# Features of a block stored 44 apart; the products of rounded values and block scales moved from GpSimd to VectorE

## The chip, the cores and the metric

One core of a Trainium2 chip runs the whole kernel. The metric is the device time of one execution in microseconds; the median of the runs shown is 1865.27 us (1863.56 to 1868.07, 3 runs).

## The reference

`reference(x, txt, Wq, Wk, Wv, Wo, w_gate, w_up, w_down)` works on 16 batches. An image of 3 x 256 x 256 becomes 256 tokens of 256 features (Sobel gradients of each channel, their magnitude, summed over the channels); 512 text tokens follow, so a batch has 768 tokens. Then comes attention with one softmax over 768 keys, and a feed-forward part whose inputs and weights are rounded to a 4-bit grid in blocks of 16 features:

```python
h = concat([tok(x), txt], axis=1)
h = h + attn(layernorm(h), Wq, Wk, Wv, Wo)
h = h + ffn(layernorm(h), w_gate, w_up, w_down)

def fp4_quant_dequant(x):            # blocks of 16 along the last dim
    scale = max(max(abs(xb)) / 6.0, 1e-12)
    q = GRID[searchsorted(MID, abs(xb / scale))] * sign(xb) * scale
def ffn(x):                          # 256 -> 704 -> 256
    hidden = silu(fp4_linear(x, w_gate)) * fp4_linear(x, w_up)
    return fp4_linear(hidden, w_down)
```

The hidden vector of a token has 704 features, that is 44 blocks of 16.

## The kernel before, in words

The unit of work is a pair of token tiles (128 tokens on the partitions, t = 0 and 1); 16 batches of 3 pairs make N = 48 pairs. The work is a software pipeline written out by hand: slot J (with j = J mod 3) holds the attention of pair J, the second layer norm and input rounding of pair J-1, the gate and up products of pair J-3 and the hidden rounding and down product of pairs J-3 and J-4, beside the image work for a later batch. Every engine has its own function `slot`, and `run` calls it for J = -5 to 52; the middle of it is a hardware loop of six slots. The weights are rounded and turned in the slots J = -5 to 2 (`weight`). Each engine works strictly in its written order; semaphores tie them together.

The hidden rounding of tile t of pair f runs like this, and it is what the change touches:

- ScalarE writes silu of the gate product into `gated` in halves of 352 features (L471), VectorE multiplies by the up product (`gate`, L979).
- VectorE takes the largest magnitude of each block (`hidden_max`, which calls `block_max`, L828), then 44 scales (`block_scales`, L834 and L836) and their reciprocals (L992).
- GpSimd multiplies the 704 values by the reciprocal scales into `ffn_v` (`ffn_arg_of`, through `times_blocks`, L348). I call this the arg product.
- VectorE meanwhile computes the row scale (`row_scales`: L999, L1001, L1002, and the two parts of the block scales, a rounded one and its rest, L1004 and L1006).
- VectorE rounds to the grid in 16 bits, in five instructions of 704 columns (L843, L847, L852, L856, L860).
- GpSimd multiplies the rounded values by the two parts of the scales (`ffn_value_of`, two instructions at L348) into `hq`, which lies in the memory of `ffn_v`. I call these the value products.
- TensorE turns `hq` (`turn_hq`, L678), ScalarE copies it out, TensorE does the down product, VectorE adds the residual (`finish`, L1016).

On VectorE, the rounding of t = 1 (pair J-4) stands near the start of slot J, followed by the row maximum of the second score tile (`row_max(1)`, L966), then the lower part of xqT (L865) and the layer norm statistics (L1069, L939). The rounding of t = 0 (pair J-3) stands at its end, followed by `residual(J, 0, 0)` (L973); the next slot begins with `gate(J-4, 1, 1)`. On GpSimd, behind the arg product of t = 0 in a slot stands the large image operation of that slot (L415, L417 or L424).

## Time and profile before

| what | value |
|---|---|
| runs | 1863.56, 1865.27 (median), 1868.07 us |
| span of the profiled execution | 1867.3 us, 2.0 us over the median and inside the spread of the runs |
| VectorE busy | 1631.2 us, 87% of the span |
| TensorE busy | 1416.8 us, 76% |
| GpSimd busy | 885.5 us, 47% |
| ScalarE busy | 847.1 us, 45% |
| mean granted TensorE clock | 0.895 |

The profiled execution has no time of its own beside its span; of the three runs the highest is 0.8 us longer than the span. Busy time is time inside instructions; on VectorE that includes time in which an instruction has been issued but does not move. The columns of a line of the trace are: start, duration, engine, line, operation, output<-input, and in brackets the idle time before it with what ended it.

### The profile page before, as it was taken

Reading aid. Unit: us, or ns where it says so; the run is one execution under the profiler, and the core shown is the slowest. Engines: PE = TensorE matmul, PEld = TensorE weight load, DVE = VectorE, ACT = ScalarE, POOL = GpSimd, SP = SyncE. Lnnn points to the kernel's source line nnn. Section 1 sums busy time; section 2 is a strip of 40 time slices with the busy share of each in tenths; the row PEclk is TensorE's granted clock in tenths of the full one; section 3 lists DMA queues with packets and bytes.
Section 4 is the critical chain, followed back from the end, with each engine's and each line's share of the span. In section 5 each row is a group of like instructions: output and inputs, shape, how many; then the busy total and the mean of one; then the engine's idle time right before and its main releaser. Section 6 shows DMA issues by size and latency. Waiting matters only on the chain.

```text
span 1867.3 us, 30718 instructions
## 1 busy us (share of the span) xinstructions
PE 1416.8 (76%) x10450; PEld 1023.6 (55%) x10450; DVE 1631.2 (87%) x3871; ACT 847.1 (45%) x1095; POOL 885.5 (47%) x608
## 2 busy tenths in 40 slices
PE   1236577788778788878778787878778887889975
PEld 1114355556556566556556565556556655667653
DVE  0675779999999999999999999899999999998876
ACT  0214254545536364545536354545536454555421
POOL 1443534554545554454544555455554545454433
PEclk6557789989999999989989999989999899999998
DMA  2010010101001010101001010101001010000000
GB/s 83 34 51 25 6 38 14 38 20 37 21 19 46 12 43 21 37 22 36 22 19 46 12 42 22 37 21 36 24 18 47 12 40 24 12 12 13 6 12 17
DMA packets 33093, 51.35 MB, mean 28 GB/s; under 512 B 1670, under 2 KB 16294, under 8 KB 32934
## 3 DMA queue, kind: packets, MB, share of 16 engines
q1 hardware_dynamic: 32934, 49.26, 7.9%
q8 instruction: 97, 1.59, 0.4%
q14 instruction: 62, 0.51, 0.1%
HBM read 36.67 MB, written 12.58 MB: 26 GB/s over the span
## 4 chain that ended last, share of the span: by engine, by line
DVE 48%; issue 25%; PE 16%; ACT 4%; POOL 4%; DMA 2%; DVEq 1%; SPq 0%; POOLq 0%; ACTq 0%
DVE ffn_s_hi L1004 8%; PE gu L542 6%; PE energy L542 5%; DVE gated L979 4%; DVE ffn_s L828 4%; PE rows L542 4%; DVE prob L966 2%; DMA img<-in_x_dram 2%; DVE stats L1120 2%; DVE xn L1030 2%; DVE yT L865 2%; POOL rstd L386 2%; DVE stats L1069 1%; DVE ffn_r L856 1%; DVE ffn_r L843 1%
## 5 line engine op out<-in xcount | busy, mean ns | idle before, releaser
L542 PE MATMUL gu<-gT,xqT 128*128 128x352 f16 x1152 | 229.6, 341 | 218.7 <-DVE gated L979 218.1
L471 ACT ACTIVATE gated<-gu,w_size 128x352 f32<-128x352 f32 x192 | 106.3, 554 | 526.8 <-PE gu L542 522.7
L348 POOL TENSOR_TENSOR ffn_v<-ffn_r,ffn_s_hi 128x704 f16<-128x704 bf16 x96 | 131.9, 1374 | 363.2 <-DVE ffn_r L860 363.2
L542 PEld LDWEIGHTS gu<-gT,xqT 128*128 128x128 f16 x1152 | 110.3, 103 | 293.9 <-DVE gated L979 236.4
L542 PE MATMUL energy<-xnT,yT 128*128 128x512 f16 (+1 forms) x1152 | 233.1, 358 | 14.6 <-issue 7.3
L542 PE MATMUL gu<-uT,xqT 128*128 128x352 f16 x1152 | 241.8, 354 | 0.0
L542 PE MATMUL rows<-vo,probT 128*128 128x256 f16 x1728 | 217.5, 283 | 9.3 <-DVE vo L865 9.3
L542 PE MATMUL rows<-dT,hqT 128*128 128x256 f16 x1728 | 208.1, 276 | 17.1 <-DVE yT L865 12.3
L542 PEld LDWEIGHTS rows<-vo,probT 128*128 128x128 f16 x1728 | 176.4, 102 | 43.9 <-DVE vo L865 10.7
L542 PEld LDWEIGHTS rows<-dT,hqT 128*128 128x128 f16 x1728 | 168.8, 99 | 47.7 <-DVE yT L865 19.2
L458 ACT CAST probT<-turn 128x768 f16<-128x768 f32 x192 | 152.9, 796 | 81.9 <-PE turn L552 75.7
L348 POOL TENSOR_TENSOR ffn_v<-gated,ffn_s 128x704 f32<-128x704 f32 x96 | 133.2, 1387 | 114.4 <-DVE ffn_s L992 114.4
L542 PEld LDWEIGHTS energy<-xnT,yT 128*128 128x128 f16 x1152 | 119.2, 106 | 121.1 <-issue 43.2
L542 PEld LDWEIGHTS gu<-uT,xqT 128*128 128x128 f16 x1152 | 125.7, 109 | 81.0
L463 ACT ACTIVATE prob<-prob,negmax 128x768 f32<-128x768 f32 x96 | 89.6, 934 | 153.4 <-DVE prob L966 153.1
L1004 DVE TENSOR_SCALAR ffn_s_hi<-ffn_s,row_s 128x44 bf16<-128x44 f32 x96 | 159.2, 1658 | 0.0
L458 ACT COPY hqT<-turn 128x1536 f16<-128x1536 f16 x96 | 137.5, 1432 | 43.9 <-PE turn L678 42.4
L979 DVE SCALAR_TENSOR_TENSOR gated<-gu,w_size,gated 128x352 f32<-128x352 f32 x192 | 111.1, 579 | 51.5 <-ACT gated L471 39.6
L348 POOL TENSOR_TENSOR ffn_v<-ffn_r,ffn_s 128x704 f16<-128x704 bf16 x96 | 133.3, 1388 | 0.0
L966 DVE TENSOR_SCALAR_CACHE_REDUCE prob<-energy,neg_qk 128x768 f32<-128x768 f32 x96 | 93.6, 975 | 23.4 <-PE energy L542 23.3
L348 POOL TENSOR_TENSOR pair_v<-pair_r,pair_s 128x512 f32<-128x512 bf16 x48 | 55.2, 1150 | 114.9 <-DVE pair_r L860 114.9
L678 PE MATMUL turn<-ident,ffn_v 128*128 128x128 f16 x1152 | 81.9, 220 | 31.6 <-DVE xnT L865 21.6
(138 smaller groups left out, 2996.5 us busy)
## 6 DMA issues: line engine op xcount, KB each, us to landing
img<-in_x_dram SPq DMA_DIRECT2D x16, 768.0 KB
out_dram<-res SPq DMA_DIRECT2D x48, 256.0 KB, 2.1
img<-in_x_dram SPq DMA_DIRECT2D x32, 381.0 KB
h<-in_txt_dram SPq DMA_DIRECT2D x32, 256.0 KB, 2.7
w_in<-in_L_ffn_w_gate_dram SPq DMA_DIRECT2D x1, 704.0 KB
w_in<-in_L_ffn_w_up_dram SPq DMA_DIRECT2D x1, 704.0 KB
w_in<-in_L_ffn_w_down_dram SPq DMA_DIRECT2D x1, 704.0 KB
w_in<-in_L_attn_Wq_dram SPq DMA_DIRECT2D x1, 256.0 KB, 2.8
```

The lines of the kernel that those rows point to most:

```text
L348: return nc.gpsimd.tensor_tensor(o.rearrange("p (n k) -> p n k", k=BLK), a.rearrange("p (n k) -> p n k", k=BLK), s.unsqueeze(2).broadcast_ ...
L386: nc.gpsimd.tensor_tensor(rstd2[:], var2[:, 3], half_pow[:], ALU.pow).then_inc(ln2_rstd, 1)
L458: nc.scalar.copy(dst, src).then_inc(done, 1)
L463: nc.scalar.activation(prob[:, t, :], prob[:, t, :], ACT.Exp, bias=negmax[:, t:t + 1], scale=-1.0, accum_out=rowsum[:, t:t + 1]).then_inc( ...
L471: nc.scalar.activation(gated[:, t, a * HALF:(a + 1) * HALF], gu[:, 0, 0:HALF], ACT.Silu, scale=w_size[:, 2, 0:1]).then_inc(silu_ready, 1)
L542: return nc.tensor.matmul(o, l, r, start=first, stop=last)
L678: last = nc.tensor.matmul(turn16[:, q, c * P:(c + 1) * P], hq[:, t, q, at:at + P], ident16[:], start=c == 0, stop=True, is_transpose=True, ...
L828: return tick(nc.vector.tensor_reduce(s, src.rearrange("p (n k) -> p n k", k=BLK), AX.X, ALU.max, apply_absolute_value=True))
L865: nc.vector.tensor_tensor(dst, src, hi, ALU.subtract).then_inc(done, 1)
L966: nc.vector.tensor_scalar(prob[:, t, :], energy_flat, neg_qk[:, 0:1], None, ALU.mult, ALU.min, accum_out=negmax[:, t:t + 1]).then_inc(max_ ...
L979: nc.vector.scalar_tensor_tensor(g, gu[:, 1, 0:HALF], w_size[:, 3, 0:1], g, ALU.mult, ALU.mult)\
L1004: high = tick(nc.vector.tensor_scalar(ffn_s_hi[:, t], s[:, 1], row_s[:, t, 1:2], None, ALU.mult))
```

## The change

A feature's place in the hidden vector changes: feature k of block n is stored at column 44k + n instead of 16n + k, so that the 16 features of a block lie 44 columns apart and the 44 block scales line up with 44 neighbouring columns. The weights gT, uT and dT are written in that order while they are turned (ScalarE and VectorE in two halves each; the GpSimd product of the down weights in two parts). The value products move to VectorE (new function `products`), with the rest of the block scales now in 16 bits (`ffn_s_lo`), two instructions of 704 columns for each tile, each with its scales repeated 16 times over the outer dimension. The arg product stays on GpSimd and reads its scales in the same way. The arg product gets a wait for the turn of the pair before it. `block_max` reads the hidden values with a step of 44 columns inside a block. The diff (without the declarations of `ffn_rounded`, which goes):

```diff
--- before.py
+++ after.py
@@ -116,8 +116,9 @@
         ffn_v = sb("ffn_v", [P, 2, INNER])
         hq = ffn_v[:, :, :].bitcast(F16).rearrange("p t (q n) -> p t q n", q=2)
         ffn_r = sb("ffn_r", [P, 3, INNER], BF16)
-        ffn_s = sb("ffn_s", [P, 2, 5, FBLK])
+        ffn_s = sb("ffn_s", [P, 2, 4, FBLK])
         ffn_s_hi = sb("ffn_s_hi", [P, 2, FBLK], BF16)
+        ffn_s_lo = sb("ffn_s_lo", [P, 2, FBLK], F16)
         row_s = sb("row_s", [P, 2, 2])
         down_s = sb("down_s", [P, 2])
         hqT = sb("hqT", [P, 2, KC, P], F16)
...
@@ -268,6 +268,22 @@
 
         WEIGHTS = ((WROWS, WGRP * D), (WROWS, WGRP * D), (P, KT * INNER))
         TURN_A = 3
+
+        def half_of(v, a):
+
+            return by_block(v)[:, a * (FBLK // 2):(a + 1) * (FBLK // 2), :]
+
+        def blocks_of(v):
+
+            return v.rearrange("p (n k) -> p n k", k=BLK)
+
+        def by_block(v):
+
+            return v.rearrange("p (k n) -> p n k", k=BLK)
+
+        def over_blocks(s):
+
+            return s.unsqueeze(1).broadcast_to([s.shape[0], BLK, s.shape[-1]])
 
         block = ctx.enter_context(nc.Block())
 
...
@@ -357,16 +373,23 @@
                     times_blocks(w, w, s[:, 3]).then_inc(w_arg, 1)
                 if what == "round":
                     pool.wait_ge(w_rounded, n + 1)
-                    times_blocks(w, wr[0:parts, 0, 0:cols], s[:, 1]).then_inc(w_quantised, 1)
+                    if n < 2:
+                        times_blocks(w, wr[0:parts, 0, 0:cols], s[:, 1]).then_inc(w_quantised, 1)
+                    else:
+                        for m in range(KT):
+                            f = slice(m * INNER, (m + 1) * INNER)
+                            last = nc.gpsimd.tensor_tensor(
+                                by_block(w[:, f]), wr[:, 0, f].rearrange("p (n k) -> p n k", k=BLK),
+                                s[:, 1, m * FBLK:(m + 1) * FBLK].unsqueeze(2).broadcast_to([P, FBLK, BLK]), ALU.mult)
+                        last.then_inc(w_quantised, 1)
 
             def ffn_arg_of(f, t):
                 pool.wait_ge(ffn_scaled, 2 * f + t + 1)
-                times_blocks(ffn_v[:, t], gated[:, t], ffn_s[:, t, 3]).then_inc(ffn_arg, 1)
-
-            def ffn_value_of(f, t):
-                pool.wait_ge(ffn_rounded, 2 * f + t + 1)
-                times_blocks(hq[:, t, 0], ffn_r[:, 2], ffn_s_hi[:, t]).then_inc(ffn_quantised, 1)
-                times_blocks(hq[:, t, 1], ffn_r[:, 2], ffn_s[:, t, 4]).then_inc(ffn_quantised, 1)
+                if there(f, -1):
+                    pool.wait_ge(hq_turned, 2 * (f - 1) + t + 1)
+                nc.gpsimd.tensor_tensor(ffn_v[:, t].rearrange("p (k n) -> p k n", k=BLK),
+                                        gated[:, t].rearrange("p (k n) -> p k n", k=BLK),
+                                        over_blocks(ffn_s[:, t, 3]), ALU.mult).then_inc(ffn_arg, 1)
 
             def slot(J, b, j, par):
                 if there(J, -4):
...
@@ -379,8 +402,6 @@
                     pool.wait_ge(channel_sum, 2 * (b + 1) + 1)
                     nc.gpsimd.tensor_tensor(grad[:, 0, 0], grad[:, 0, 0], grad[:, 0, 2], ALU.add)\
                         .then_inc(channel_sum, 1)
-                if there(J, -4):
-                    ffn_value_of(J - 4, 1)
                 if there(J, -1):
                     pool.wait_ge(ln2_var, J - 1 + 1)
                     nc.gpsimd.tensor_tensor(rstd2[:], var2[:, 3], half_pow[:], ALU.pow).then_inc(ln2_rstd, 1)
...
@@ -423,9 +444,6 @@
                         pool.wait_ge(image_tokens, bs)
                     nc.gpsimd.tensor_tensor(grad[:, 0], smooth[:, :, :, 2:PADW], smooth[:, :, :, 0:D],
                                             ALU.subtract).then_inc(grad_x, 1)
-                if there(J, -3):
-                    ffn_value_of(J - 3, 0)
-
             run(pool, slot, weight)
 
 
...
@@ -447,8 +465,9 @@
                     for k in range(KT):
                         act.wait_ge(w_turned, TURN_A + n * KT + k + 1)
                         if n < 2:
-                            nc.scalar.copy((gT, uT)[n][:, 0, k].rearrange("p (a b) -> p a b", a=2),
-                                           turn[:, :, 0:HALF]).then_inc(w_hi, 1)
+                            for a in range(2):
+                                last = nc.scalar.copy(half_of((gT, uT)[n][:, 0, k], a), blocks_of(turn[:, a, 0:HALF]))
+                            last.then_inc(w_hi, 1)
                         else:
                             nc.scalar.copy(dT[:, 0, :, k * P:(k + 1) * P],
                                            turn_flat.rearrange("p (c n) -> p c n", c=KC)).then_inc(w_hi, 1)
...
@@ -825,8 +844,7 @@
                 dve.wait_ge(vec_step, step_now() if mark is None else mark)
 
             def block_max(src, s):
-                return tick(nc.vector.tensor_reduce(s, src.rearrange("p (n k) -> p n k", k=BLK), AX.X, ALU.max,
-                                                    apply_absolute_value=True))
+                return tick(nc.vector.tensor_reduce(s, src, AX.X, ALU.max, apply_absolute_value=True))
 
             def block_scales(s, mark):
 
...
@@ -904,7 +922,7 @@
                 w, s, r = wbuf[0:parts, 0:cols], wscale[0:parts, :, 0:cols // BLK], wr[0:parts, :, 0:cols]
                 if what == "scale":
                     dve.wait_ge(ffn_w_loaded, 16 * (n + 1))
-                    mark = block_max(w, s[:, 0])
+                    mark = block_max(blocks_of(w), s[:, 0])
                     settle(mark)
                     tick(nc.vector.tensor_reduce(wmax[0:parts, 0:1], s[:, 0], AX.X, ALU.max))
                     settle()
...
@@ -923,8 +941,11 @@
                         at = TURN_A + n * KT + k + 1
                         if n < 2:
                             w2 = (gT, uT)[n]
-                            lo_part(w2[:, 1, k].rearrange("p (a b) -> p a b", a=2), turn[:, :, 0:HALF],
-                                    w2[:, 0, k].rearrange("p (a b) -> p a b", a=2), w_hi, at, w_lo)
+                            dve.wait_ge(w_hi, at)
+                            for a in range(2):
+                                last = nc.vector.tensor_tensor(half_of(w2[:, 1, k], a), blocks_of(turn[:, a, 0:HALF]),
+                                                               half_of(w2[:, 0, k], a), ALU.subtract)
+                            last.then_inc(w_lo, 1)
                         else:
                             lo_part(dT[:, 1, :, k * P:(k + 1) * P], turn_flat.rearrange("p (c n) -> p c n", c=KC),
                                     dT[:, 0, :, k * P:(k + 1) * P], w_hi, at, w_lo)
...
@@ -981,7 +1002,7 @@
 
                 def hidden_max(f, t):
                     dve.wait_ge(gated_ready, 4 * f + 2 * t + 2)
-                    return block_max(gated[:, t], ffn_s[:, t, 0])
+                    return block_max(by_block(gated[:, t]), ffn_s[:, t, 0])
 
                 def hidden_scales(f, t, mark):
 
...
@@ -1003,8 +1024,16 @@
                     settle(inverse)
                     high = tick(nc.vector.tensor_scalar(ffn_s_hi[:, t], s[:, 1], row_s[:, t, 1:2], None, ALU.mult))
                     settle(high)
-                    tick(nc.vector.scalar_tensor_tensor(s[:, 4], s[:, 1], row_s[:, t, 1:2], ffn_s_hi[:, t],
+                    tick(nc.vector.scalar_tensor_tensor(ffn_s_lo[:, t], s[:, 1], row_s[:, t, 1:2], ffn_s_hi[:, t],
                                                         ALU.mult, ALU.subtract))
+
+                def products(f, t, mark):
+
+                    settle(mark)
+                    q = ffn_r[:, 2].rearrange("p (k n) -> p k n", k=BLK)
+                    for part, s in enumerate((ffn_s_hi[:, t], ffn_s_lo[:, t])):
+                        nc.vector.tensor_tensor(hq[:, t, part].rearrange("p (k n) -> p k n", k=BLK), q,
+                                                over_blocks(s), ALU.mult).then_inc(ffn_quantised, 1)
 
                 def finish(f, t, bank):
 
...
@@ -1047,7 +1076,6 @@
 
                 if old:
                     dve.wait_ge(ffn_arg, 2 * (J - 4) + 2)
-                    dve.wait_ge(ffn_quantised, 4 * (J - 4) + 2)
                     mark = upper_half(ffn_v[:, 1], ffn_r)
                     mark = exponent(ffn_r, mark)
                     mark = rounding_constant(ffn_r, mark)
...
@@ -1056,9 +1084,11 @@
                 if old:
                     mark = add_constant(ffn_r, mark)
                 if old:
-                    grid_value(ffn_r, mark).then_inc(ffn_rounded, 1)
+                    mark = tick(grid_value(ffn_r, mark))
                 if att:
                     row_max(1)
+                if old:
+                    products(J - 4, 1, mark)
                 if there(J, -2):
                     q = (j - 2) % PAIRS
                     lo_part(xqT[:, q, 1].rearrange("p a k t -> p (a k t)"), turn[:, 0, :],
...
@@ -1087,7 +1117,7 @@
                                                             ALU.subtract, ALU.mult))
                 if prev:
                     settle(mark)
-                    mark = block_max(pair_x[:], pair_s[:, 0])
+                    mark = block_max(blocks_of(pair_x[:]), pair_s[:, 0])
                 if att:
 
                     dve.wait_ge(exp_ready, 2 * J + 2)
...
@@ -1178,8 +1208,6 @@
                 if ffn:
                     gate(J - 3, 1, 0)
                     dve.wait_ge(ffn_arg, 2 * (J - 3) + 1)
-                    if old:
-                        dve.wait_ge(ffn_quantised, 4 * (J - 4) + 4)
                     mark = upper_half(ffn_v[:, 0], ffn_r)
                     mark = exponent(ffn_r, mark)
                 if old:
...
@@ -1187,11 +1215,13 @@
                 if ffn:
                     mark = rounding_constant(ffn_r, mark)
                     mark = add_constant(ffn_r, mark)
-                    grid_value(ffn_r, mark).then_inc(ffn_rounded, 1)
+                    mark = tick(grid_value(ffn_r, mark))
                 if att:
                     residual(J, 0, 0)
-
-            STEPS_TURN = 316
+                if ffn:
+                    products(J - 3, 0, mark)
+
+            STEPS_TURN = 328
 
             def around(turn_no):
                 if turn_no is None:
```

## Rows read from the trace of the kernel before

**Rows 1.** The page: the span, and busy time, share, instructions of each engine.
```profile
span 1867.3 us, 30718 instructions
PE 1416.8 (76%) x10450; PEld 1023.6 (55%) x10450; DVE 1631.2 (87%) x3871; ACT 847.1 (45%) x1095; POOL 885.5 (47%) x608
```

**Rows 2.** Busy time in a stretch: us; PE, PEld, DVE, ACT, POOL; clock, DMA, GB/s.
```profile
260.00:1020.00 760.00, 618.02 (x4658) 448.72 (x4659) 715.15 (x1698) 380.58 (x490) 388.08 (x268) 0.93 0.09 28
```

**Rows 3.** Instructions of VectorE by line and shape: busy us, mean ns, idle before.
```profile
L1004 DVE TENSOR_SCALAR ffn_s_hi<-ffn_s,row_s 128x44 bf16<-128x44 f32 x96 | 159.2, 1658 | 0.0
...
L966 DVE TENSOR_SCALAR_CACHE_REDUCE prob<-energy,neg_qk 128x768 f32<-128x768 f32 x96 | 93.6, 975 | 23.4 <-PE energy L542 23.3
...
L828 DVE TENSOR_REDUCE ffn_s<-gated 128x44 f32<-128x704 f32 x96 | 85.1, 886 | 3.3
...
L860 DVE TENSOR_TENSOR ffn_r<-ffn_r 128x704 bf16<-128x704 bf16 x96 | 50.4, 525 | 3.3
...
L834 DVE TENSOR_SCALAR ffn_s<-ffn_s 128x44 f32<-128x44 f32 x96 | 37.5, 391 | 3.3
...
L939 DVE TENSOR_TENSOR var<-stats 128x2 f32<-128x2 f32 x96 | 33.3, 346 | 3.3
...
L828 DVE TENSOR_REDUCE pair_s<-pair_x 128x32 f32<-128x512 f32 x48 | 32.9, 686 | 1.7
```

**Rows 4.** Instructions of VectorE in order of time, around the start of a slot.
```profile
902.37 0.52 DVE L860 TENSOR_TENSOR ffn_r<-ffn_r 128x704 bf16<-128x704 bf16 x1
902.82 0.48 DVE L973 SCALAR_TENSOR_TENSOR h<-rows,rinv,h 128x256 f32<-128x256 f32 x1
...
904.74 1.00 DVE L834 TENSOR_SCALAR ffn_s<-ffn_s 128x44 f32<-128x44 f32 x1
905.66 0.17 DVE L836 TENSOR_SCALAR ffn_s<-ffn_s 128x44 f32<-128x44 f32 x1
...
915.12 0.58 DVE L939 TENSOR_TENSOR var<-stats 128x2 f32<-128x2 f32 x1
```

**Rows 5.** Instructions of GpSimd in order of time, the same stretch.
```profile
904.31 1.39 POOL L348 TENSOR_TENSOR ffn_v<-ffn_r,ffn_s 128x704 f16<-128x704 bf16 x1
906.28 1.39 POOL L348 TENSOR_TENSOR ffn_v<-gated,ffn_s 128x704 f32<-128x704 f32 x1 [0.58 <-DVE ffn_s L992]
...
914.29 1.39 POOL L348 TENSOR_TENSOR ffn_v<-ffn_r,ffn_s 128x704 f16<-128x704 bf16 x1
...
933.10 3.43 POOL L417 TENSOR_TENSOR vdiff<-img 128x1536 f32<-128x1536 f32 x1
```

**Rows 6.** What VectorE waited for between 300 and 1700 us: total, times, longest.
```profile
DVE gated L979 <- ACT gated L471: 18.6, 27, 1.4
...
DVE prob L966 <- PE energy L542: 3.2, 4, 1.1
```

**Rows 7.** Instructions of GpSimd by line and shape: busy us, mean ns, idle before.
```profile
L348 POOL TENSOR_TENSOR ffn_v<-gated,ffn_s 128x704 f32<-128x704 f32 x96 | 133.2, 1387 | 114.4 <-DVE ffn_s L992 114.4
...
L402 POOL TENSOR_TENSOR vsum<-img 128x1536 f32<-128x1536 f32 x16 | 55.6, 3473 | 41.2 <-DMA img<-in_x_dram 41.2
...
L406 POOL TENSOR_TENSOR hsum<-vdiff 128x1536 f32<-128x1536 f32 x16 | 44.8, 2798 | 0.0
...
L377 POOL TENSOR_TENSOR grad<-grad 128x512 f32<-128x512 f32 x16 | 20.3, 1271 | 1.6 <-ACT grad L534 1.6
...
L348 POOL TENSOR_TENSOR w_in<-w_in,wscale 88x2048 f32<-88x2048 f32 x2 | 7.4, 3676 | 11.1 <-DVE wscale L915 11.1
...
L348 POOL TENSOR_TENSOR w_in<-w_in,wscale 128x1408 f32<-128x1408 f32 x1 | 2.6, 2587 | 3.3 <-DVE wscale L915 3.3
```

**Rows 8.** Line 1002: duration ns min/median/max, first and last start.
```profile
L1002 DVE TENSOR_TENSOR down_s<-row_s,w_size x96: 140/1306/1315, 263.4 to 1852.0; 128x1 f32<-128x1 f32 x96
```

**Rows 9.** Who waited for whom over the whole span: total, times, longest.
```profile
PE turn L678 <- POOL ffn_v L348: 9.9, 8, 2.4
```

**Rows 10.** Instructions of ScalarE by line and shape: the copies of turned weights.
```profile
L450 ACT CAST gT<-turn 128x704 f16<-128x704 f32 x2 | 1.5, 746 | 19.4 <-PE turn L552 19.4
```

More of the change, by code:

```diff
@@ L217, in early_fusion_kernel @@
         ffn_arg = sem("ffn_arg")
-        ffn_rounded = sem("ffn_rounded")
         ffn_quantised = sem("ffn_quantised")
```

## The prediction

> **What bounds the kernel now.** I read the page first: VectorE is busy for 87% of the span, TensorE for 76%, GpSimd for 47% [rows 1]. The average hides the shape, so next the stretches: between 260 and 1020 us, in the steady loop, VectorE is busy for 715.15 of 760 us, 94% [rows 2]. A slot's length there is the sum of what VectorE does in its written order. Then the groups by line, to see what that busy time is made of. The costliest line of VectorE is one that touches 44 columns and takes 1658 ns in the mean [rows 3]: it is not working, it is held. The timeline says by what: L834 starts at 904.74 and ends only when the second value product of GpSimd (904.31, 1.39 us) is over [rows 4, 5]. L1002 is 140 ns at its shortest and 1306 at its median, and stands beside the arg product of 1387 ns [rows 7, 8]. So a VectorE instruction of some kinds stands still while GpSimd works, and that counts as busy. What is gained by taking work from GpSimd is such holds, and only those; what it costs is VectorE time, which is the bound.
>
> **Part 1, the value products on VectorE.** The nearest row is L860: two 16-bit inputs, a 16-bit output, 704 columns, 525 ns [rows 3]; and what follows it starts 0.45 us after it (902.37 to 902.82) [rows 4]. The new ones have the same types in size and the same innermost step of 1; only the scales' row is read again 16 times. I take 0.45 us each, so 0.9 us for a tile's two. There are 192 of them: 86 us of VectorE time added. The upper bound is one column a cycle: L828 takes 686 ns for 512 columns and 886 ns for 704 [rows 3], hence 1.04 ns a column and 153 ns fixed, and 0.36 us more for each product. Below 0.45 nothing speaks, since no two-input row of VectorE is faster for 704 columns.
>
> **Part 2, what this takes away.** (a) The hold of L834 by the value products of t = 0: its mean is 391 ns where its successor L836 takes 170 for the same 44 columns; against 0.185 us that is 96 x 0.206 = 19.7 us [rows 3, 4]. (b) The gate at a slot's start waits at times for ScalarE, 18.6 us in the steady part, and the row maximum behind it for TensorE, 3.2 us [rows 6]. The new products of t = 0 stand before that gate and fill these waits. (a) and (b) make 41.5 us against 48 x 0.9 = 43 us of added products of t = 0: I take a net cost of 2 us. In the slot at 902 it is 0.9 - 0.82 = 0.08 us. (c) L939 behind the value products of t = 1: 0.58 us at 915.12, held until 914.29 + 1.39 = 915.68 [rows 4, 5]; in the mean 346 ns where half of them are not held, so 96 x (0.346 - 0.16) = 17.9 us [rows 3]. (d) L966 is 975 ns in the mean and 0.92 where GpSimd is idle: 5.3 us [rows 3]. The products of t = 1 cost 48 x 0.9 = 43 us, so with (c) and (d) their net is 20 us. Nothing waits in their place: xqT and the statistics behind them are ready.
>
> **Part 3, what stays.** The great hold, L1004 with 159.2 us [rows 3], is not from the value products. In a slot with image work the arg product of t = 0 ends, L1002 gets through, and the image operation that stands next on GpSimd (L417 at 933.10, 3.43 us [rows 5]) takes hold before L1004 does. The change leaves that order alone, so I give it nothing.
>
> **Part 4, the arg product.** It stays on GpSimd, but with scales that step with every column instead of once in 16. The trace has both kinds. With scales fixed over 16 columns: 2587 ns for 1408 columns and 3676 for 2048, so 1.70 ns a column and 0.19 us fixed, which gives the 1387 ns for 704 [rows 7]. With two inputs that both step: L377 takes 1271 ns for 512 and L402 3473 for 1536, 2.15 ns a column [rows 7], while L406, also with both stepping but reading two places 8 bytes apart, takes 2798, which is again 1.70. The new arg product reads two unrelated tensors, so I take the row of L402 and L377: 0.17 + 704 x 2.15 = 1.68 us, 0.29 more. The bounds are 0 and 0.29 more; a gain isn't excluded, since the rows of 44 are fewer than the rows of 16, but 1.70 holds for rows of 16 and of 256 alike. Nothing hides it: L1002 waits for the end of the arg product in both tiles, at 906.28 + 1.39 = 907.67 as at its median [rows 5, 8]. Some 90 of 96 are exposed (at the loop's end there is slack): 26 us. The new wait of the arg product for the turn of the pair before asks for work that TensorE does a slot earlier; free. If it were late, the channel sums and the layer norm's power behind it on GpSimd would wait too.
>
> **Part 5, the block maximum.** L828 reads 704 columns and now steps by 44 columns (176 bytes) from one value to the next. No instruction of VectorE in this trace reads so. From below: 886 ns as now, 1.04 ns a column, that is one value a cycle whatever the address. From above: half that rate, 0.73 us more, 96 times, 70 us on the bound. I take the lower end, since the rows of L828 show a rate that the engine's cycle sets. A rule speaks against it: the Trainium skill, "SBUF — State Buffer", section Specifications (TRN2), says that lines are 16 bytes and that an access needs at least two hits in a line for full bandwidth; by that rule each value here costs a new line, and the sum would come out as rival B's. No row of before shows it.
>
> **Part 6, the ends.** Weights: the ScalarE copies of 746 ns [rows 10] become two each, and so do the subtractions on VectorE, with the fixed part paid again, and their outputs are strided; four times some 0.5 us, 2 us. In the last slots, without attention, TensorE waits for the value products, up to 2.4 us at a time [rows 9]. There they come 1.7 us sooner (0.9 behind L860 instead of 2.8), three times: 5 us less.
>
> **The sum.** 2 + 20 + 26 + 2 - 5 = +45 us on a span of 1867.3, hence 1912; the runs' median is 2.0 below the span, so 1910 us, 2.4% slower. The holds freed pay half of the products' price, the waits filled a quarter.
>
> **Rivals.** (A) The arg product keeps its 1.39 us: the sum is 19 us, 1884. For it: L406 and the broadcast forms run at 1.70. Against: L402, L377 and L417 [rows 5, 7], all ordinary pairs of inputs, run at 2.1 or more. (B) The block maximum runs at half rate: 70 us on either, 1954 or 1980. It decides as soon as a step of 176 bytes costs a second cycle. (C) The products run at one column a cycle: 192 x 0.36 = 69 us, 1979. Against it are L860's 525 ns and the equal sizes of the types. (D) Faster: the arg product gets shorter, as its 16 rows of 44 take the place of 44 rows of 16. From the 19 us of (A) it is no slower than before at 0.21 us less, 1.18 us each; at 1.0 us the time is 1884 - 35 = 1849. The price of rows of 16 and of 256 being alike speaks against it. (E) No change to be measured: the holds freed are worth more than I count, because TensorE, which waits for the gates, gives some back; there the products of t = 1 would have to be free, and (A) hold: 1865.
>
> **How the numbers follow.** Forecast 0.31; A 0.25; B 0.28 in its two forms; C 0.05; D 0.06; E 0.05. A difference of 0.2% (about 4 us) is what a measurement of this kernel can tell from no change. The range takes the forecast, A with some 8 us to its low side, and B with its higher form: 1876 to 1984; it leaves out D, E and a little of the others, 0.18 in all. Slower by over 0.2%: 0.87; within 0.2%: 0.06; faster by over 0.2%: 0.07.
>
> **What would show it.** In the profile after: 192 products of 704 columns on VectorE at 525 ns (C: 886); L834 at 0.19 and L939 at 0.16 in the mean; L828 at 886 ns (B: 1620); the arg product at 1.68 us (A: 1.39), and L1002 at a median of 1.6; L1004 still at some 160 us; VectorE near 95% in the loop. The prediction is wrong if L1004's holds go, if the steady loop stops being VectorE's, or if the block maximum or the products run at another rate.

## The result and the profile after

The changed kernel takes 1978.09 us in the median (1976.14 to 1985.94, 4 runs), the kernel before 1865.8 in the same comparison: a ratio of 1.0607, 95% interval 1.0578 to 1.0636. It is 112 us slower, where 45 us slower was forecast. The span of its profiled execution is 1977.9 us, 110.6 over that of before.

The page of the changed kernel, its span and busy times, beside [rows 1]:

```profile
span 1977.9 us, 30798 instructions
PE 1452.2 (73%) x10450; PEld 1034.5 (52%) x10450; DVE 1765.0 (89%) x4067; ACT 859.4 (43%) x1099; POOL 652.1 (33%) x417
```

A stretch of its steady loop (us; busy PE, PEld, DVE, ACT, POOL; granted clock, DMA share, GB/s), beside [rows 2]:

```profile
260.00:1020.00 760.00, 596.98 (x4399) 428.97 (x4396) 726.14 (x1695) 362.14 (x468) 266.06 (x171) 0.92 0.08 27
```

GpSimd lost 233 us of work and VectorE gained 134; VectorE is now busy for 726.14 of 760 us, 96%, and remains the bound. Where its time went is in its groups by line and shape (busy us, mean ns, idle before), beside [rows 3]:

```profile
L1025 DVE TENSOR_SCALAR ffn_s_hi<-ffn_s,row_s 128x44 bf16<-128x44 f32 x96 | 147.7, 1539 | 0.0
L847 DVE TENSOR_REDUCE ffn_s<-gated 128x44 f32<-128x704 f32 x96 | 139.1, 1449 | 3.3
...
L1023 DVE TENSOR_TENSOR down_s<-row_s,w_size 128x1 f32<-128x1 f32 x96 | 105.6, 1100 | 0.0
L987 DVE TENSOR_SCALAR_CACHE_REDUCE prob<-energy,neg_qk 128x768 f32<-128x768 f32 x96 | 93.3, 972 | 19.9 <-PE energy L561 19.9
...
L1027 DVE SCALAR_TENSOR_TENSOR ffn_s_lo<-ffn_s,row_s,ffn_s_hi 128x44 f16<-128x44 f32 x96 | 58.9, 613 | 3.4
...
L1035 DVE TENSOR_TENSOR ffn_v<-ffn_r,ffn_s_hi 128x704 f16<-128x704 bf16 x96 | 49.8, 519 | 0.2
L1035 DVE TENSOR_TENSOR ffn_v<-ffn_r,ffn_s_lo 128x704 f16<-128x704 bf16 x96 | 49.8, 519 | 0.0
```

The two products (L1035) take 519 ns each. The block maximum (L847, before L828 with 886 ns) takes 1449 ns: 54 us more in all, the largest single item. L1023 is the L1002 of before. The mean granted TensorE clock was 0.878 here and 0.895 before, but TensorE is not what cost the time: the row maximum (L987, before L966), which waits for it, had 19.9 us of idle time in front of it, less than the 23.4 of before. GpSimd's arg product, beside [rows 7]:

```profile
L390 POOL TENSOR_TENSOR ffn_v<-gated,ffn_s 128x704 f32<-128x704 f32 x96 | 161.0, 1677 | 528.1 <-DVE ffn_s L1013 528.1
```

The start of a slot in order of time, beside [rows 4], shows the products and the maximum. L1035 stands where VectorE used to run on into the gate, the maximum takes 1.45 us, and L852 behind it (L834 before, 1.00 us at that place) is free at 0.19:

```profile
922.82 0.48 DVE L994 SCALAR_TENSOR_TENSOR h<-rows,rinv,h 128x256 f32<-128x256 f32 x1
923.22 0.52 DVE L1035 TENSOR_TENSOR ffn_v<-ffn_r,ffn_s_hi 128x704 f16<-128x704 bf16 x1
923.65 0.52 DVE L1035 TENSOR_TENSOR ffn_v<-ffn_r,ffn_s_lo 128x704 f16<-128x704 bf16 x1
...
925.33 1.45 DVE L847 TENSOR_REDUCE ffn_s<-gated 128x44 f32<-128x704 f32 x1
926.81 0.19 DVE L852 TENSOR_SCALAR ffn_s<-ffn_s 128x44 f32<-128x44 f32 x1
```

A third item stands in the first 300 us, the writing of the turned gate weights (ScalarE's copy, VectorE's subtraction), beside [rows 10]:

```profile
L946 DVE TENSOR_TENSOR gT<-turn,gT 128x352 f16<-128x352 f32 x4 | 6.7, 1856 | 4.9 <-ACT gT L469 4.9
L469 ACT CAST gT<-turn 128x352 f16<-128x352 f32 x4 | 6.6, 1909 | 19.3 <-PE turn L571 19.3
```

Half the columns take two and a half times as long: 1909 ns for 352 against 746 for 704.

### The profile page after: what moved, and what is told of

It reads as the page before. It is cut to its first block, busy times and chain, and to the rows that moved or that the text cites. A ratio compares the mean times of both kernels' runs of the same rounds, so it can differ in the third digit from the quotient of the medians.

```text
span 1977.9 us, 30798 instructions
## 1 busy us (share of the span) xinstructions
PE 1452.2 (73%) x10450; PEld 1034.5 (52%) x10450; DVE 1765.0 (89%) x4067; ACT 859.4 (43%) x1099; POOL 652.1 (33%) x417
## 4 chain that ended last, share of the span: by engine, by line
DVE 58%; issue 25%; PE 9%; POOL 3%; ACT 2%; DMA 2%; DVEq 1%; SPq 0%; ACTq 0%
DVE ffn_s_hi L1025 7%; DVE ffn_s L847 7%; PE gu L561 5%; DVE gated L1000 4%; DVE ffn_v L1035 3%; DVE xn L1059 2%; DMA img<-in_x_dram 2%; DVE prob L987 2%; DVE down_s L1023 2%; DVE ffn_r L874 2%; DVE ffn_r L861 2%; PE rows L561 2%; POOL rstd L407 2%; DVE stats L1099 2%; DVE stats L1150 2%
## 5 line engine op out<-in xcount | busy, mean ns | idle before, releaser
L561 PE MATMUL gu<-gT,xqT 128*128 128x352 f16 x1152 | 236.0, 348 | 267.8 <-DVE gated L1000 267.5
L390 POOL TENSOR_TENSOR ffn_v<-gated,ffn_s 128x704 f32<-128x704 f32 x96 | 161.0, 1677 | 528.1 <-DVE ffn_s L1013 528.1
L561 PE MATMUL energy<-xnT,yT 128*128 128x512 f16 (+1 forms) x1152 | 241.6, 366 | 20.5 <-DVE prob L987 8.4
L561 PE MATMUL gu<-uT,xqT 128*128 128x352 f16 x1152 | 247.4, 360 | 0.0
L407 POOL TENSOR_TENSOR rstd<-var,half_pow 128x2 f32<-128x2 f32 x48 | 33.5, 699 | 385.1 <-DVE var L977 385.1
L1025 DVE TENSOR_SCALAR ffn_s_hi<-ffn_s,row_s 128x44 bf16<-128x44 f32 x96 | 147.7, 1539 | 0.0
L847 DVE TENSOR_REDUCE ffn_s<-gated 128x44 f32<-128x704 f32 x96 | 139.1, 1449 | 3.3
L987 DVE TENSOR_SCALAR_CACHE_REDUCE prob<-energy,neg_qk 128x768 f32<-128x768 f32 x96 | 93.3, 972 | 19.9 <-PE energy L561 19.9
L697 PEld LDWEIGHTS turn<-ident,ffn_v 128*128 128x128 f16 x1152 | 70.8, 100 | 70.4 <-DVE xnT L883 55.2
```

What stands on the lines that cost most here:

```text
L390: nc.gpsimd.tensor_tensor(ffn_v[:, t].rearrange("p (k n) -> p k n", k=BLK), gated[:, t].rearrange("p (k n) -> p k n", k=BLK), over_blocks( ...
L407: nc.gpsimd.tensor_tensor(rstd2[:], var2[:, 3], half_pow[:], ALU.pow).then_inc(ln2_rstd, 1)
L561: return nc.tensor.matmul(o, l, r, start=first, stop=last)
L697: last = nc.tensor.matmul(turn16[:, q, c * P:(c + 1) * P], hq[:, t, q, at:at + P], ident16[:], start=c == 0, stop=True, is_transpose=True, ...
L847: return tick(nc.vector.tensor_reduce(s, src, AX.X, ALU.max, apply_absolute_value=True))
L987: nc.vector.tensor_scalar(prob[:, t, :], energy_flat, neg_qk[:, 0:1], None, ALU.mult, ALU.min, accum_out=negmax[:, t:t + 1]).then_inc(max_ ...
```

## The experiments

**Three prices, one at a time, and what is left.** The theory is that each of these items lies on VectorE's path, so that the prices add; the rival that something else, TensorE or ScalarE or the holds, takes the place of whatever is removed. First the block maximum over neighbours:

```diff
-                    return block_max(by_block(gated[:, t]), ffn_s[:, t, 0])
+                    return block_max(blocks_of(gated[:, t]), ffn_s[:, t, 0])
```

> The changed kernel, but the block maximum of the hidden values reads 16 neighbouring columns for each of its 44 outputs instead of 16 columns that lie 44 apart. That gives the maxima of other groups of features than the scales belong to; every instruction, type and size stays. Theory (the step is the price, and it lies on the bound): the reduction falls from 1449 to 886 ns, 96 x 0.56 = 54 us less, 1924 us. Rival (the added products or a wait behind them set the time, and TensorE or ScalarE is the next limit): the reduction may get shorter, but less than half of it comes back, over 1950 us.

Measured: 1922.39 us, 1.0308 of before (1.0271 to 1.0345). Against the changed kernel's 1.0607 that is 0.0299, 56 us. The reduction of this kernel is back:

```profile
L847 DVE TENSOR_REDUCE ffn_s<-gated 128x44 f32<-128x704 f32 x96 | 85.1, 886 | 3.3
```

All of it came back; the rival falls for this term. Next the arg product:

```diff
-                nc.gpsimd.tensor_tensor(ffn_v[:, t].rearrange("p (k n) -> p k n", k=BLK),
-                                        gated[:, t].rearrange("p (k n) -> p k n", k=BLK),
-                                        over_blocks(ffn_s[:, t, 3]), ALU.mult).then_inc(ffn_arg, 1)
+                times_blocks(ffn_v[:, t], gated[:, t], ffn_s[:, t, 3]).then_inc(ffn_arg, 1)
```

> The changed kernel, but the arg product on GpSimd takes each scale for 16 neighbouring columns, as before the change, so values are multiplied by scales of other blocks; all else stays. Theory: it takes 1387 ns again instead of 1677, the instruction that takes the row scale times the down weights' size waits 0.29 us less in each of some 90 tiles, 26 us less, 1952 us. Rival: the arg product is hidden behind something that is as late, the wait moves to the instruction behind it, under 8 us less, over 1970 us.

Measured: 1948.96 us, 1.0454 (1.0420 to 1.0487), so 0.0153 or 29 us less than the changed kernel. Its arg product, and the instruction that waits for the end of it (1100 ns in the changed kernel):

```profile
L1021 DVE TENSOR_TENSOR down_s<-row_s,w_size 128x1 f32<-128x1 f32 x96 | 79.6, 829 | 0.0
...
L364 POOL TENSOR_TENSOR ffn_v<-gated,ffn_s 128x704 f32<-128x704 f32 x96 | 133.1, 1386 | 528.9 <-DVE ffn_s L1011 506.4 <-PE turn L695 22.6
```

0.29 us less on GpSimd, 0.27 less on VectorE: nothing hides it. Then the weights, where the two halves with `half_of` give way to one copy and one subtraction in the plain order:

```diff
-                            for a in range(2):
-                                last = nc.scalar.copy(half_of((gT, uT)[n][:, 0, k], a), blocks_of(turn[:, a, 0:HALF]))
-                            last.then_inc(w_hi, 1)
+                            nc.scalar.copy((gT, uT)[n][:, 0, k].rearrange("p (a b) -> p a b", a=2),
+                                           turn[:, :, 0:HALF]).then_inc(w_hi, 1)
```

> The changed kernel, but the gate and up weights are stored in their own order, with neighbouring columns written one after the other (one copy on ScalarE, one subtraction on VectorE for each), while the down weights stay as the change has them; so the down product pairs features with weights of others. Theory: 16 instructions of 1.9 us become 8 of 0.75 and 0.89 us, all of it on the way in the first 260 us, 12 us less and nothing in the loop, 1966 us. Rival: the weights are ready early enough, no difference, 1978 us.

Measured: 1966.64 us, 1.0546 (1.0504 to 1.0588): 0.0061 or 11 us less. The size is the least certain of the three, since this interval and the changed kernel's overlap a little; the rows of this kernel have the old prices again:

```profile
L882 DVE TENSOR_TENSOR gT<-turn,gT 128x704 f16<-128x704 f32 x2 | 1.8, 883 | 2.3 <-ACT gT L468 2.3
L468 ACT CAST gT<-turn 128x704 f16<-128x704 f32 x2 | 1.5, 746 | 20.1 <-PE turn L570 20.1
```

The three together:

> The three edits of the other kernels of this call together, with what each gets wrong: block maxima over neighbours, arg product with scales fixed over 16 columns, gate and up weights in their own order. What is left of the change is the two products on VectorE at two columns a cycle and their removal from GpSimd. Theory (the prices add): 1978 - 54 - 26 - 12 = 1886 us, 20 us over the kernel before, which is the price that was forecast for moving the products. Rival (the move itself costs its full 86 us of VectorE time, since the holds freed come back elsewhere): 1930 us or more.

Measured: 1879.06 us, 1.0077 (1.0047 to 1.0107), 14 us over its kernel before. So 14 + 56 + 29 + 11 = 110 us of the 112. What is left is the move of the products, with two small things that came with it (the spread order of the down weights and the arg product's new wait); the rows of this kernel show what it lifted, where L849 is the L834 and L954 the L939 of [rows 3]:

```profile
L849 DVE TENSOR_SCALAR ffn_s<-ffn_s 128x44 f32<-128x44 f32 x96 | 17.9, 186 | 3.3
...
L954 DVE TENSOR_TENSOR var<-stats 128x2 f32<-128x2 f32 x96 | 15.8, 164 | 3.3
```

391 and 346 ns have become 186 and 164: 37 us of holds are gone, and the products that lifted them cost some 86. The other part of the price came back as idle time that the products fill: by the pages VectorE is busy for 1675.1 of 1876.9 us here and for 1631.2 of 1867.3 before, so 34 us less idle. 86 - 37 - 34 = 15 us, about the 14 measured.

**The move undone, and the move without the new layout.** In the next kernel the products are on GpSimd again, in the new layout:

```diff
+            def ffn_value_of(f, t):
+                pool.wait_ge(ffn_rounded, 2 * f + t + 1)
+                for q, s in enumerate((ffn_s_hi[:, t], ffn_s_lo[:, t])):
+                    nc.gpsimd.tensor_tensor(hq[:, t, q].rearrange("p (k n) -> p k n", k=BLK),
+                                            ffn_r[:, 2].rearrange("p (k n) -> p k n", k=BLK),
+                                            over_blocks(s), ALU.mult).then_inc(ffn_quantised, 1)
...
-                if old:
-                    products(J - 4, 1, mark)
```

> The changed kernel in its new layout, but the products of rounded values and block scales are made on GpSimd again, at their old places, with the scales stepping with every column; the result is the reference's. Theory (each hold ends with the GpSimd instruction, each of which is 0.29 us longer in this layout): against the changed kernel VectorE loses 86 us of products and gets back the holds of 20 and 18 us and the idle time of 20 us, each grown by the longer products (0.6 us for a pair of them in 96 tiles, at most 50 us): between 1960 and 1995 us, with 1975 as the middle. Rival (the moved products are what made the change slow): 1900 us or less.

Measured: 1966.68 us, 1.0557 (1.0520 to 1.0594). The layout alone, without the move, costs 5.6%; the move adds 0.5% to that. The intervals of this and of the changed kernel (1.0578 to 1.0636) overlap a little, so of the move here only its smallness is shown. Its products on GpSimd take 1450 and 1452 ns, less than the 1677 that I had taken for them (0.29 us over their old time):

```profile
L398 POOL TENSOR_TENSOR ffn_v<-ffn_r,ffn_s_lo 128x704 f16<-128x704 bf16 x96 | 139.3, 1452 | 0.0
L398 POOL TENSOR_TENSOR ffn_v<-ffn_r,ffn_s_hi 128x704 f16<-128x704 bf16 x96 | 139.2, 1450 | 355.2 <-DVE ffn_r L891 355.2
...
L973 DVE TENSOR_TENSOR var<-stats 128x2 f32<-128x2 f32 x96 | 41.6, 434 | 3.3
...
L865 DVE TENSOR_SCALAR ffn_s<-ffn_s 128x44 f32<-128x44 f32 x96 | 21.4, 222 | 3.3
```

The time came out in the expected range, but not by the expected parts. The hold of L973 (L939 before) came back, 434 ns against 164; that of L865 (L834 before) hardly did, 222 ns against 186, since the longer reduction in front of it covers the GpSimd instruction that held it and is not held itself (in one slot it runs from 919.88 for 1.46 us, GpSimd's product from 919.83 for 1.46). In its place VectorE's idle time (span less busy time) went from 212.9 to 253.2 us.

The opposite case: old layout throughout, products on VectorE, each scale read 16 times in a row:

```diff
         def over_blocks(s):
-            return s.unsqueeze(1).broadcast_to([s.shape[0], BLK, s.shape[-1]])
+            return s.unsqueeze(2).broadcast_to([s.shape[0], s.shape[-1], BLK])
         def by_block(v):
-            return v.rearrange("p (k n) -> p n k", k=BLK)
+            return v.rearrange("p (n k) -> p n k", k=BLK)
```

> The changed kernel with the old layout of features everywhere (blocks of 16 neighbours), the products still on VectorE with 16-bit scales, but each scale now read 16 times in a row. The result is the reference's. Theory: the reduction is back at 886 ns, the arg product at 1387, the weights at their old price; the products run at one column a cycle, 886 ns instead of 519, 0.36 us more in each of 192: 1886 + 69 = 1955 us. Rival (a scale that stands still still allows two columns a cycle): 1886 us.

Measured: 1937.14 us, 1.0401 (1.0366 to 1.0436). The products run at one column a cycle, since the scale stands still for 16 columns:

```profile
L1035 DVE TENSOR_TENSOR ffn_v<-ffn_r,ffn_s_hi 128x704 f16<-128x704 bf16 x96 | 84.9, 884 | 0.2
L1035 DVE TENSOR_TENSOR ffn_v<-ffn_r,ffn_s_lo 128x704 f16<-128x704 bf16 x96 | 84.8, 884 | 0.0
```

884 ns against 519 is 70 us in 192 instructions; the kernel is 58 us over the one with all three edits, since 12 us of it fill VectorE's idle time (189.7 us of the span here, 201.8 there), most of it waits of the gates. So the layout does what it is for, it saves those 58 us; it costs 96 elsewhere.

**What a step costs.** Two kernels with other steps measure the disputed price by itself. The block maximum of t = 0 and t = 1, in the first with 2 and 4 columns between the values:

```diff
-                    return block_max(by_block(gated[:, t]), ffn_s[:, t, 0])
+                    if t:
+                        return tick(nc.vector.tensor_reduce(
+                            ffn_s[:, 1, 0].rearrange("p (m s) -> p m s", s=4),
+                            gated[:, 1].rearrange("p (m k s) -> p m s k", k=BLK, s=4), AX.X, ALU.max,
+                            apply_absolute_value=True))
```

> The changed kernel with other steps between the 16 values of a block, as a measurement of what a step costs: the block maximum of t = 0 reads columns 2 apart (8 bytes), that of t = 1 columns 4 apart (16 bytes), instead of 44 apart; the gate weights are written 2 columns apart (4 bytes), the up weights 11 apart (22 bytes), two halves each. The maxima and the weights then belong to other features. Theory (the price comes with the distance of successive values, from some distance below 176 bytes on): 886 ns at 8 bytes and between 886 and 1450 at 16. Rival (any step other than one column costs it, since the price lies in the order, not in the distance): 1450 ns for both. For the weights, the same with 0.5 and 1.9 us for 352 columns.

> The same with longer steps: block maximum of t = 0 with columns 11 apart (44 bytes), of t = 1 with columns 22 apart (88 bytes); gate weights one after the other but still in two halves (352 columns), up weights 22 apart (44 bytes). The maxima and the weights belong to other features. Theory (one price beyond some distance): 1450 ns at both steps, up weights 1.9 us, gate weights 0.5 us on ScalarE. Rival (the price grows with the distance): under 1300 ns at 44 bytes.

Measured (duration ns min/median/max of the line, L1022 is t = 0 and L1018 is t = 1), first with 2 and 4 columns, one run, 1944.74 us:

```profile
L1018 DVE TENSOR_REDUCE ffn_s<-gated x48: 1403/1420/1486, 280.6 to 1925.6; 128x44 f32<-128x704 f32 x48
L1022 DVE TENSOR_REDUCE ffn_s<-gated x48: 885/886/887, 269.0 to 1917.2; 128x44 f32<-128x704 f32 x48
```

then with 11 and 22 columns, one run, 1971.39 us:

```profile
L1018 DVE TENSOR_REDUCE ffn_s<-gated x48: 1620/1623/1629, 279.6 to 1952.5; 128x44 f32<-128x704 f32 x48
L1022 DVE TENSOR_REDUCE ffn_s<-gated x48: 1384/1399/1427, 267.0 to 1943.6; 128x44 f32<-128x704 f32 x48
```

A step of 8 bytes is free, one of 16 bytes costs 0.53 us, about as much as the 0.56 at 176, and beyond that it stays between 1399 and 1623 ns, not in order of the distance. The rule that I had set against the forecast, the Trainium skill's two hits in a 16-byte line ("SBUF — State Buffer", section Specifications (TRN2)), agrees with these four numbers: two fp32 values 8 bytes apart share a line, 16 bytes apart they don't. Any other limit between 8 and 16 bytes would fit them as well, since no step between was tried, and why 88 bytes cost more than 44 or 176 stays open. The writes of the weights in the same two kernels, ScalarE's copies of 352 columns of 16 bits, with gate and up weights 2 and 11 columns apart, and then 1 and 22:

```profile
L477 ACT CAST uT<-turn 128x352 f16<-128x352 f32 x4 | 6.5, 1880 | 5.1 <-PE turn L581 5.1
...
L477 ACT CAST gT<-turn 128x352 f16<-128x352 f32 x4 | 1.9, 551 | 19.5 <-PE turn L581 19.5
```

```profile
L477 ACT CAST uT<-turn 128x352 f16<-128x352 f32 x4 | 6.6, 1896 | 4.9 <-PE turn L581 4.9
...
L477 ACT CAST gT<-turn 128x352 f16<-128x352 f32 x4 | 1.6, 455 | 20.1 <-PE turn L581 20.1
```

455 ns side by side, 551 at 4 bytes, 1880 at 22 bytes, 1896 at 44 and 1909 at 88. Where between 4 and 22 bytes the price sets in wasn't tried, nor why a write costs more than a read.

**A version without long steps on VectorE.** The hidden values keep their old order; GpSimd's arg product puts them 44 apart as it writes.

```diff
+                nc.gpsimd.tensor_tensor(by_block(ffn_v[:, t]), blocks_of(gated[:, t]),
+                                        ffn_s[:, t, 3].unsqueeze(2).broadcast_to([P, FBLK, BLK]), ALU.mult)\
+                    .then_inc(ffn_arg, 1)
```

> A version of the change with the reference's result that reads nothing with a long step on VectorE: the hidden values and the gate and up weights stay in their old order; the arg product on GpSimd reads them so, with each scale fixed over 16 columns, and writes its 704 results 44 columns apart, so that only the rounding and the products on VectorE, and the down weights, have the new order. Theory: block maximum 886 ns, weights at their old price, arg product 1.61 us, as the down weights' product with such an output took in the changed kernel: 1879 us of the three edits together plus 92 x 0.22 = 20, 1899 us, still slower than the kernel before. Rival (GpSimd's spread writes cost as much as ScalarE's): over 3 us for the arg product and over 2000 us.

Measured: 1882.29 us, 1.0090 (1.0069 to 1.0112), 17 us over its kernel before, where 34 were forecast. The arg product with spread writes takes 1505 ns, not 1.61 us:

```profile
L390 POOL TENSOR_TENSOR ffn_v<-gated,ffn_s 128x704 f32<-128x704 f32 x96 | 144.5, 1505 | 469.8 <-DVE ffn_s L1009 469.8
```

Even its 0.12 us over the 1387 ns of before hardly reach VectorE. The three lines that it and the image operation behind it hold take 80.3 + 142.4 + 59.6 = 282 us here (L1019, L1021, L1023) and 284 in the kernel with the three edits. In the timeline the next GpSimd instruction starts 1.37 us after the arg product, where it started 1.34 us after it in that kernel, and the hold of L1019 ends with that start and not with the recorded end:

```profile
905.77 1.51 POOL L390 TENSOR_TENSOR ffn_v<-gated,ffn_s 128x704 f32<-128x704 f32 x1 [1.26 <-DVE ffn_s L1009]
907.14 3.42 POOL L436 TENSOR_TENSOR grad<-grad 128x1536 f32<-128x1536 f32 x1
...
905.87 1.31 DVE L1019 TENSOR_TENSOR down_s<-row_s,w_size 128x1 f32<-128x1 f32 x1
907.10 3.50 DVE L1021 TENSOR_SCALAR ffn_s_hi<-ffn_s,row_s 128x44 bf16<-128x44 f32 x1
```

This version computes the same as the change, and is still slower than the kernel before.

**Is the mechanism of the holds right?** The same reading of the profile says which of GpSimd's work is dear: the image operations, which take GpSimd 2.8 to 3.5 us each and hold VectorE for most of that (L1004: 3495 ns at the longest, 232 at the shortest), where VectorE does such an operation in some 1.8. So they were moved instead, in the kernel before (one of the five shown):

```diff
-                    nc.gpsimd.tensor_tensor(vdiff[:, :, :, 1:D + 1], img[:, :, 2:4, :], img[:, :, 0:2, :],
-                                            ALU.subtract).then_inc(vdiff_ready, 1)
...
+                    nc.vector.tensor_tensor(vdiff[:, :, :, 1:D + 1], img[:, :, 2:4, :], img[:, :, 0:2, :],
+                                            ALU.subtract).then_inc(vdiff_ready, 1)
```

> The kernel before, with the five image operations of 1536 columns of each batch moved from GpSimd to VectorE, at the places where VectorE used their results or was held by them; the result is the reference's. Theory (VectorE is the bound, and what GpSimd costs it is the time that it holds VectorE's instructions): the holds of 3.25, 3.25 and 2.6 us before the rounded scales and of 3.1 and 2.4 us before the pair's exponents go, 14.6 us a batch, for five instructions of 1.75 us that start 1.67 apart, 8.3 us: 6.3 x 16 = 100 us less than the kernel before, 1765 us. Rival (GpSimd's work really runs beside VectorE's, and the holds would only move to other instructions): 5 x 1.67 x 16 = 134 us added with little in return, 1900 us or more.

Measured: 1776.80 us, 0.9535 (0.9504 to 0.9566), 85 us faster than the kernel before, so the rival falls. The hold of L1004 (L978 here, 1658 ns before) is mostly gone, and that of the pair's exponents (L847 before, L821 here) altogether; the first row is of the kernel before:

```profile
L847 DVE TENSOR_SCALAR pair_r<-pair_r 128x512 uint16<-128x512 uint16 x48 | 91.6, 1908 | 1.6
...
L978 DVE TENSOR_SCALAR ffn_s_hi<-ffn_s,row_s 128x44 bf16<-128x44 f32 x96 | 37.8, 394 | 0.0
...
L821 DVE TENSOR_SCALAR pair_r<-pair_r 128x512 uint16<-128x512 uint16 x48 | 14.1, 294 | 1.6
```

The forecast was 100 us, with 234 us of holds (14.6 a batch) in these two lines. They gave 121 + 78 = 199. Against that the layer norm's instruction (L1030 before, L1004 here), which was not in the forecast, fell from 62.4 to 44.6 us. The gate waits longer for ScalarE between 300 and 1700 us, where [rows 6] had 18.6:

```profile
DVE gated L953 <- ACT gated L445: 40.9, 34, 2.4
```

Over the whole span other waits shrank by nearly as much, and VectorE's idle time is 238.1 us after 236.1. So what is missing to the forecast lies in the holds, 35 us short of it, less what the layer norm's instruction gave back.

With the two channel sums moved as well, and with this move and the last version of the products together:

> The kernel before with the five image operations on VectorE and the two channel sums of 512 columns of each batch with them, right before their result is used; the result is the reference's. Theory: two holds of 1.33 us a batch become 0.25 each, 2.2 us, for two instructions that start 0.6 us apart: 16 x 1.0 = 16 us less than with the five alone, 1761 us. Rival (the holds only move on to the instructions behind, since the arg product is still there): no change or slower, 1777 us or more.

> The five image operations on VectorE, and the 16-bit products on VectorE in the version whose arg product writes 44 columns apart; the result is the reference's. Theory (the prices add, and the move of the products costs its 14 us, and 20 us for the longer arg product, whatever else GpSimd has to do): 1777 + 34 = 1811 us. Rival (with nearly nothing left on GpSimd, the holds that the products lift are worth their price): 1777 us or less.

Measured: 1769.98 us, 0.9491 (0.9475 to 0.9507), and 1798.09 us, 0.9639 (0.9623 to 0.9655). The channel sums brought 7 us, or 8 by the ratios, half of what was forecast (their interval and the 0.9504 to 0.9566 of the five alone just touch). The first of them is itself held, 1241 ns against 738 for the second, by GpSimd's first product of the pair's input rounding, which ends at 866.62 + 1.06 us:

```profile
L1077 DVE TENSOR_TENSOR grad<-grad 128x512 f32<-128x512 f32 x16 | 19.9, 1241 | 0.0
L1080 DVE TENSOR_TENSOR grad<-grad 128x512 f32<-128x512 f32 x16 | 11.8, 738 | 0.6
...
866.62 1.06 POOL L348 TENSOR_TENSOR pair_v<-pair_x,pair_s 128x512 f32<-128x512 f32 x1 [2.18 <-DVE pair_s L1068]
...
866.99 1.23 DVE L1077 TENSOR_TENSOR grad<-grad 128x512 f32<-128x512 f32 x1
```

With the image operations away, the move of the products, in the version that writes apart, still costs: 1798.09 against 1776.80 is 21 us, or 19 by the ratios to their kernels before (0.9639 and 0.9535). 34 were forecast, 20 of them for the longer arg product, which again hardly counts; the rival, 1777 us or less, falls. The version with 1769.98 us is the fastest of all here, and its products are on GpSimd.

## Why the prediction was right and wrong

- **The sign and the bound** were right: VectorE is the limit before and after, and the time is slower by the sum of what it does. The size was not: 45 us forecast, 112 measured.
- **Part 5 is the step that failed.** "I take the lower end", 886 ns for a block maximum whose values lie 176 bytes apart, was 1449 ns, 56 us by the experiment. The upper bound of half rate (1620) was named, with rival B, and by its form with the longer arg product (1980) it comes close to the time; but it was given 0.28 and not the forecast. That 1980 lies so near 1978 is in part luck: B had 14 us too much for the maximum (70, measured 56), and 9 too little for the weights. The argument for the lower end was an empty one: the rows of L828 show their 1.04 ns a column only for neighbouring values.
- **Part 6, the weights,** was mis-sized: 2 us forecast, 11 measured. I paid the fixed part twice and named the spread outputs without pricing them; 352 columns took 1909 ns, where the same copy with neighbouring outputs takes 455.
- **Part 4, the arg product,** held: 1.68 us forecast, 1677 ns measured; 26 us forecast, 29 measured. No time is hidden there. I had looked for it in the median of L1002, which the mean (885 to 1100 ns) shows better: the hold is 1.60 us in one tile and 0.7 in the other (timeline of after, 913.53 and 928.54), so the median fell to 802 ns. In one respect my picture was too simple: the holds of L1004 and L1006 shifted against each other (L1027 has 613 ns, L1006 had 419, and L1025 fell from 1658 to 1539). The three lines L1023, L1025 and L1027 together went from 84.9 + 159.2 + 40.2 to 105.6 + 147.7 + 58.9, 27.9 us more, which is the arg product's growth from 133.2 to 161.0. That L1004's hold would stay was right in the sum.
- **Parts 1 and 2, the move,** held in the sum: 519 ns for a product (525 forecast), L852 at 187 ns, and a net of 2 + 20 - 5 = 17 us against 14 us measured (9 to 20 by the interval). Two of its terms missed and cancelled: (d), 5.3 us from the row maximum, did not come (975 ns before, 972 after), and the idle time that the products fill was 34 us over the whole span, where the waits of (b) and the ends were put at 22 + 5.
- **The rivals:** A and C are out by their durations (1677 and 519 ns), D and E by the time. B is what happened in kind, with 1449 ns in place of its 1620, together with a price of the weights that no rival had.

## What to carry to other kernels

When data is laid out anew so that one instruction gets faster, price every other reader and writer of that data by its new step, in bytes; where no row shows such a step on the engine that is the bound, its lower end is no forecast (here the price lay three quarters of the way from 886 to 1620 ns). One kernel that keeps the old step in a single place measures it. Where an engine's busy time is high, look for lines whose mean is far over their minimum, and in the timeline for the instruction of another engine with which they end: where they are held like this, the gain of moving work off the holder is the hold's length less the work's length on the held engine. Here that came to a loss of 14 us for 16-bit products and a gain of 85 us for the large image operations.

## What was not expected of the hardware

- VectorE's reduction of 704 fp32 values takes 886 ns with 4 or 8 bytes between values and 1420, 1399, 1623 and 1447 ns (medians) with 16, 44, 88 and 176.
- ScalarE's copy of 352 columns to 16 bits takes 455, 551, 1880, 1896 and 1909 ns with 2, 4, 22, 44 and 88 bytes between outputs; VectorE's subtraction with such an output, and one input with the same step, goes the same way (1856 ns at 88 bytes). GpSimd's fp32 product with outputs 176 bytes apart is recorded only 0.12 us longer for 704 columns (1505 against 1387 ns), and what follows it starts only 0.03 us later.
- GpSimd's product with scales that step costs 1677 ns when its inputs and output are fp32, but 1450 when all three are 16 bits wide.
